# A gated cross-attention and mixture-of-experts kernel: router logits in fp32, w1 loaded earlier, w2 through four stages, first expert tiles reordered

### What does this kernel compute?

```python
# x (8,512,256), ctx (8,512,192); E=8 experts, H=1024, K=2
def xattn(q, kv):                                  # 4 heads of 64
    attn = softmax(heads(q @ Wq.T) @ heads(kv @ Wk.T).T / 8)
    return merge(attn @ heads(kv @ Wv.T)) @ Wo.T + bo
def ffn(x):
    logits = ln(x, rls, rlb) @ router_w.T + router_b
    topw, topi = top_k(softmax(logits), 2); topw /= topw.sum(-1)
    expert_e = gelu(ln(x, els_e, elb_e) @ w1_e.T + b1_e) @ w2_e.T + b2_e
    return sum over the two chosen e of topw * expert_e(x)
x = x + tanh(g_xattn) * xattn(layernorm(x), ctx)
x = x + tanh(g_ffn) * ffn(layernorm(x))
```

### Which lines change?

The router logits are computed from one fp32 copy of the turned rows, with fp32 weights, in place of three fp16 products; POOL and VectorE no longer split those rows. Batch 0 takes four pieces of w1 and batches 1 to 6 two each, so that the last batch has none; every second piece is scaled on ScalarE. w2 uses four stage buffers, the two new ones in space that attention leaves and that the hidden layer uses later; five of its sixteen low halves are made on POOL. The order of the first five tiles against the last side steps and w2 splits is new, and ScalarE makes the high half of the hidden rows for tiles 0 to 5 (before: 1 and 2). The routing steps stand about one unit earlier in each batch.

```diff
-SCALAR_HIGH = (1, 2)
+SCALAR_HIGH = range(6)
+TURNED_EARLY = 4
-                   "zT0": 9.5, "zT1": 10, "v0": 10.5, "v1": 11.5, "logits": 12, "prefix": 15.5}
+                   "zT0": 9.5, "zT1": 10, "v0": 10.5, "logits": 11, "v1": 11.5, "prefix": 15}
-        W2_FIRST_UNIT = 5
+        W2_AT = {0: 0, 1: 1, 2: 2, 3: 3, 5: 4, 6: 5, 7: 6, 8: 7, 9: 8, 10: 9, 12: 10}
+        W2_ON_POOL = (1, 3, 6, 8, 13)
+        stages = stage + [late[:, 0:1024], late[:, 1024:2048]]
+        def w1_pieces(b):
+            return range(0, 4) if b == 0 else range(2 * b + 2, 2 * b + 4) if b < B - 1 else ()
...
 # SyncE, load_w2(n)
-                    sp.wait_ge(w2_lo_done, n - 1)
+                elif n == 2:
+                    sp.wait_ge(side_mm, 16 * (B - 2) + BOTH.index("xT1") + 1)
+                elif n == 3:
+                    sp.wait_ge(side_mm, 16 * (B - 1) + POST.index("oT1") + 1)
+                else:
+                    before = max(m for m in range(n) if w2_stage(m) == w2_stage(n))
+                    sp.wait_ge(*low_done(before))
...
 # POOL
+            def w2_low(n):
+                pool.wait_ge(w2_scaled, W2_ON_POOL.index(n) + 1)
+                pool.tensor_tensor(w2_piece(n, 1), stages[w2_stage(n)][:, :], w2_piece(n, 0), ALU.subtract).then_inc(w2_pool_done, 1)
+            residual(B - 2)
+            w2_low(W2_ON_POOL[0])
+            w2_low(W2_ON_POOL[1])
+            scale_of_z(B - 2)
+            w2_low(W2_ON_POOL[2])
+            scatter(B - 3)
+            w2_low(W2_ON_POOL[3])
             residual(B - 1)
-            scatter(B - 2)
+            scatter(B - 2, (0,))
+            w2_low(W2_ON_POOL[4])
+            scatter_rest(B - 2)
...
 # ScalarE
-                if step.turned:
-                    act.activation({"xT": xT_hi, "zT": zrT_hi}[step.kind][:, c, :], src, ACT.Copy).then_inc(turned_hi, 1)
+                elif step.kind == "zT":
+                    act.activation(zrT[:, c, :], src, ACT.Copy).then_inc(zT_copied, 1)
+                if n in W2_ON_POOL:
+                    act.activation(held[:, :], held[:, :], ACT.Copy, scale=W_SCALE).then_inc(w2_scaled, 1)
+            w2_high(AFTER_EVEN)
             act.wait_ge(tables, 1)
             rows_high(0)
             side(LAST["oT0"], B - 1, last)
             side(LAST["oT1"], B - 1, last)
-            w2_high(AFTER_EVEN)
             w2_high(AFTER_EVEN + 1)
-            rows_high(1)
-            gelus(0)
             w2_high(AFTER_EVEN + 2)
             w2_high(AFTER_EVEN + 3)
+            rows_high(1)
+            act.wait_ge(w2_lo_done, low_done(PIECES - 2)[1])
+            gelus(0)
+            hidden_high(0)
+            w2_high(AFTER_EVEN + 4)
+            gelus(1)
             normalise_z(B - 1, range(NT_TOK))
...
 # TensorE
-                            pairs += three(zrT_hi[:, k, toks], zrT_lo[:, k, toks], rw_hi[:, k, :], rw_lo[:, k, :])
+                        last = products(dst[:, j * E:(j + 1) * E], [(zrT[:, k, toks], rw_sc[:, k, :]) for k in range(DC)])
...
             rows_turn(0, 0)
-            finish("oT0", "oT1", "out0", "out1")
+            finish("oT0", "oT1")
+            rows_turn(1, 1)
             hidden(0, expert_of(0))
-            rows_turn(1, 1)
+            finish("out0", "out1")
             hidden(1, expert_of(1))
-            finish("zT0", "zT1")
             rows_turn(2, 0)
             back(0, expert_of(0), 0)
+            finish("zT0", "zT1")
+            hidden(2, expert_of(2))
             finish("logits")
-            hidden(2, expert_of(2))
-            finish("prefix")
-            pe.wait_ge(side_done, OWN_STEPS - 1)
             rows_turn(3, 1)
             back(1, expert_of(1), 1)
+            finish("prefix")
             hidden(3, expert_of(3))
+            pe.wait_ge(side_done, OWN_STEPS - 1)
             rows_turn(4, 0)
...
 # VectorE
             rows_split(0, 0, expert_of(0))
             finish("oT0", "oT1")
+            rows_affine(1, 1, expert_of(1))
             w2_low(AFTER_EVEN)
             w2_low(AFTER_EVEN + 1)
+            w2_low(AFTER_EVEN + 3)
+            rows_low(1)
             finish("out0", "out1")
...
             split_hidden(0, 0)
-            w2_low(AFTER_EVEN + 2)
-            w2_low(AFTER_EVEN + 3)
-            finish("zT0", "zT1")
             w2_low(AFTER_EVEN + 4)
             rows_split(2, 0, expert_of(2))
+            split_hidden(1, 1)
+            finish_rows(0, 0, expert_of(0))
             finish("logits")
             for n in range(12):
                 routing(B - 1, n)
-            finish_rows(0, 0, expert_of(0))
-            split_hidden(1, 1)
+            rows_split(3, 1, expert_of(3))
             for n in range(12, 17):
                 routing(B - 1, n)
             finish("prefix")
-            rows_split(3, 1, expert_of(3))
-            plan_mixed()
             split_hidden(2, 0)
             finish_rows(1, 1, expert_of(1))
             rows_split(4, 0, expert_of(4))
+            plan_mixed()
             split_hidden(3, 1)
```

More of the change, by code:

```diff
@@ L132, in build @@
         oT_lo = late[:, 3584:4096].bitcast(F16).rearrange("p (c s) -> p c s", c=DC)
-        zrT_hi = late[:, 4096:4608].bitcast(F16).rearrange("p (c s) -> p c s", c=DC)
-        zrT_lo = late[:, 4608:5120].bitcast(F16).rearrange("p (c s) -> p c s", c=DC)
+        zrT = late[:, 4096:5120].rearrange("p (c s) -> p c s", c=DC)
         x2 = late[:, 5120:6144].rearrange("p (j d) -> p j d", j=NT_TOK)
@@ L239, in build @@
         rows_ready, rows_sent = sem("rows_ready"), sem("rows_sent")
-        stage_scaled, stage_hi, stage_lo = sem("stage_scaled"), sem("stage_hi"), sem("stage_lo")
+        stage_scaled, stage_hi, stage_lo = [sem(f"stage_scaled{i}") for i in range(2)], sem("stage_hi"), sem("stage_lo")
         w2_hi_done, w2_lo_done = sem("w2_hi_done"), sem("w2_lo_done")
+        w2_in = [sem(f"w2_in{i}") for i in range(4)]
+        w2_scaled, w2_pool_done = sem("w2_scaled"), sem("w2_pool_done")
         pads_ready, pads_sent, tables = sem("pads_ready"), sem("pads_sent"), sem("tables")
@@ L284, in __init__, with numbered @@
                 self.kind, self.half = name.rstrip("01"), int(name[-1]) if name[-1].isdigit() else 0
                 self.bank_before, self.needs = bank_before, needs
-        def numbered(names, n0, turned0, own0, hi0, kinds=TURNED):
-            steps, turned, own, hi, at = [], turned0, own0, hi0, {}
+        def numbered(names, n0, own0, hi0, xT0, zT0):
+            steps, hi, at = [], hi0, {}
+            count = {"xT": xT0, "zT": zT0, "own": own0}
             for i, name in enumerate(names):
-                is_turned = name.rstrip("01") in kinds
+                kind = name.rstrip("01")
+                of = kind if kind in FREED_BY else "own"
@@ L293, in numbered @@
                 before = steps[i - 2] if i > 1 else None
[L294 to L299, removed]
@@ L300, in numbered @@
-            return steps
-        FIRST = numbered(["k0", "k1", "xT0", "xT1", "q0", "q1", "v0", "v1"], 0, 0, 0, 0)
-        LAST = {step.name: step for step in numbered(POST, 16 * B - 8, TURNED_STEPS, OWN_STEPS - 8, 8 * B - 2, ())}
+                bank_before = (FREED_BY.get(before.kind, side_done), before.k + 1) if before else (side_done, own0 - 1 + i)
+                at[name] = (READY_BY.get(kind, side_done), count[of] + 1)
+                steps.append(Step(name, i % 2, n0 + i, count[of], hi, bank_before, at.get(NEEDS.get(name))))
@@ L307, in steps_of @@
+                count[of] += 1
+                hi += kind in ("oT", "k", "q", "v")
+            return steps
+        FIRST = numbered(["k0", "k1", "xT0", "xT1", "q0", "q1", "v0", "v1"], 0, 0, 0, 0, 0)
+        LAST = {step.name: step for step in numbered(POST, 16 * B - 8, OWN_STEPS - 6, 8 * B - 2, TURNED_STEPS, 2 * B - 2)}
         def steps_of(b):
-            if isinstance(b, int) and b == 0:
-                return numbered(PRE, 8, 2, 6, 6)
-            names = POST if isinstance(b, int) and b == B - 1 else BOTH
@@ L313, in steps_of @@
-            return numbered(names, b * 16, b * 4, b * 12, b * 8 + 4)
+            if b == 0:
+                return numbered(PRE, 8, 6, 6, 2, 0)
+            return numbered(POST if b == B - 1 else BOTH, b * 16, b * 12, b * 8 + 4, b * 2 + 2, b * 2 - 2)
         def wait(eng, s, n):
@@ L383, in is_single, with turned_early @@
             return isinstance(j, int) and j < SINGLE_TILES
+        def turned_early(j):
+            return isinstance(j, int) and j < TURNED_EARLY
         def scalar_takes_high(j):
@@ L394, in build, with w2_stage, w2_loads_before, low_done @@
         assert (EARLY_TILES, SINGLE_TILES) == (5, 3) and PIECES - AFTER_EVEN == 5
-        W2_FIRST_UNIT = 5
-        assert W2_FIRST_UNIT + AFTER_EVEN <= UNITS
+        W2_AT = {0: 0, 1: 1, 2: 2, 3: 3, 5: 4, 6: 5, 7: 6, 8: 7, 9: 8, 10: 9, 12: 10}
+        W2_ON_POOL = (1, 3, 6, 8, 13)
+        assert sorted(W2_AT.values()) == list(range(AFTER_EVEN))
+        stages = stage + [late[:, 0:1024], late[:, 1024:2048]]
+        def w2_stage(n):
```

(168 more changed lines are left out.)

70 lines of the change are left out of this document (31 added, 39 removed).

### What did one profiled run look like?

The page is one execution under the profiler, slowest core; times in us unless marked ns, Lnnn a source line. Parts: engine busy times, 40 slices in busy tenths (PEclk is TensorE's granted clock), DMA queues, the critical chain, the costliest instruction groups (busy, mean ns, idle before and its releaser), DMA issues.

```text
span 826.1 us, 22790 instructions
## 1 busy us (share of the span) xinstructions
PE 721.2 (87%) x7172; PEld 586.0 (71%) x7173; DVE 621.2 (75%) x1519; ACT 439.2 (53%) x873; POOL 374.8 (45%) x339
## 2 busy tenths in 40 slices
PE   3799989898988986656879899999999999999993
PEld 1367767666666665444668789877898989999983
DVE  3488898989898988885588877656777777777771
ACT  3388878788888874743634233333333333333330
POOL 4264656979697878405053233211213422233332
PEclk9699999999999998757999999999999999999997
DMA  7533526373727172655253232222265323233322
GB/s 181 140 82 119 143 83 168 110 192 100 204 84 205 48 206 97 186 171 171 81 169 66 41 52 47 50 35 41 35 185 115 54 48 51 42 47 51 51 27 27
DMA packets 67567, 82.71 MB, mean 100 GB/s; under 512 B 7072, under 2 KB 61600, under 8 KB 67296
## 3 DMA queue, kind: packets, MB, share of 16 engines
q1 hardware_dynamic: 53968, 63.44, 27.7%
q0 software_dynamic: 13520, 18.23, 13.0%
HBM read 44.25 MB, written 29.00 MB: 89 GB/s over the span
## 4 chain that ended last, share of the span: by engine, by line
PE 60%; DVE 17%; ACT 7%; DMA 6%; issue 6%; POOL 2%; DVEq 1%; SPq 0%; ACTq 0%; POOLq 0%
PE psum L945 52%; PE psum L1029 4%; DVE arena L1388 3%; DVE neg_max L1515 2%; PE psum L969 2%; DMA stage<-in_w2T 2%; DMA rows_r<-expert_rows 2%; ACT arena L816 2%; PE psum L1094 1%; DVE arena L1415 1%; DVE late L1561 1%; DMA acc_rows<-v_y,y_idx 1%; ACT rows_w L786 1%; DVE v_z L1544 1%; ACT rows_b L786 1%
## 5 line engine op out<-in xcount | busy, mean ns | idle before, releaser
L945 PE MATMUL psum<-v_z,w_hi 128*128 128x256 f16 (+1 forms) x1280 | 205.3, 266 | 10.4 <-ACT late L882 6.2
L945 PE MATMUL psum<-arena,late 128*128 x1728 | 196.1, 274 | 7.2 <-DVE v_y L1587 2.7
L882 ACT ACTIVATE late<-psum,b_s 128x256 f32<-128x256 f32 (+1 forms) x320 | 124.5, 452 | 146.5 <-PE psum L945 146.0
L945 PEld LDWEIGHTS psum<-arena,late 128*128 128x128 f16 x1728 | 169.4, 98 | 28.3 <-issue 8.1
L945 PE MATMUL psum<-v_z,w_lo 128*128 128x256 f16 (+1 forms) x640 | 169.5, 265 | 0.0
L945 PEld LDWEIGHTS psum<-v_z,w_hi 128*128 x1280 | 115.7, 99 | 32.2 <-issue 12.5
L729 POOL DMA_INDIRECT out<-v_y,y_idx x40 | 63.9, 1597 | 147.4 <-DVE v_y L1587 105.8
L729 POOL DMA_INDIRECT acc_rows<-v_y,y_idx x32 | 51.8, 1618 | 158.4 <-DVE v_y L1587 141.5
L816 ACT ACTIVATE arena<-psum,neg_max 128x512 f32<-128x512 f32 x128 | 88.7, 693 | 30.9 <-DVE neg_max L1515 30.3
L1561 DVE TENSOR_TENSOR late<-late 128x512 f16<-128x512 f32 x144 | 99.3, 693 | 4.7
L1388 DVE TENSOR_TENSOR arena<-psum,arena 128x512 f16<-128x512 f32 x128 | 87.3, 682 | 11.0 <-ACT arena L830 10.8
(11 more groups left out here) (229 smaller groups left out, 1154.2 us busy)
## 6 DMA issues: line engine op xcount, KB each, us to landing
arena<-arena SPq DMA_DIRECT2D x96, 128.0 KB, 2.4
rows_r<-expert_rows SPq DMA_DIRECT2D x32, 260.0 KB
stage<-in_w1T SPq DMA_DIRECT2D x16, 512.0 KB
stage<-in_w2T SPq DMA_DIRECT2D x16, 512.0 KB
arena<-in_x SPq DMA_DIRECT2D x8, 512.0 KB, 4.3
late<-in_x SPq DMA_DIRECT2D x8, 512.0 KB, 5.1
acc_rows<-late SPq DMA_DIRECT2D x8, 512.0 KB, 2.9
arena<-in_ctxT SPq DMA_DIRECT2D x8, 384.0 KB, 5.5
```

The source lines that it names most:

```text
L882: last = act.activation(hid[:, m, cols], bank_h[m][:, cols], ACT.Gelu, bias=b1_s[:, bass.ds(e * HC + 2 * m + i, 1)], scale=1.0 / W_SCALE)
L945: last = pe.matmul(dst, a, b_, start=start and i == 0, stop=stop and i == len(pairs) - 1)
```

### How long did it take before?

| | before |
|---|---|
| median of 3 runs | 830.94 us (828.13 to 831.98) |
| profiled execution, its own time | 827.84 us |
| its span | 826.1 us |
| granted TensorE clock, mean | 0.948 |
| PE busy | 721.2 us (87%) |
| VectorE (DVE) busy | 621.2 us (75%) |
| ScalarE (ACT) busy | 439.2 us (53%) |
| GpSimd (POOL) busy | 374.8 us (45%) |
| chain that ended last | PE 60%, DVE 17%, ACT 7%, DMA 6%, issue 6% |

### What was expected?

It took PE and VectorE to bound the first seven batches, VectorE the last, and PE after 440 us. Gains of 1 + 8 + 6 + 3 = 18 us, less 2 for new orders, gave 831 less 16 = 815 us, range 803 to 826.

### What happened to the run time?

Slower: a run takes 2.9% more time than it did.

The changed kernel takes 853.74 us (852.42 to 854.03), the kernel before beside it 829.54 us: a ratio of 1.029, 95% interval 1.025 to 1.034. The profiled execution took 853.7 us, its span is 852.0.

What follows compares the result with a forecast made beforehand.

Steps and rivals of the forecast that it cites:

- the seven batches before the last: Balanced attention batches: PE and VectorE set the pace and keep their work, so 2 us gained together, less 1 in batch 0.
- the added weights in batch 0: Batch 0, first attention batch: two more pieces of w1 there give perhaps 1 us of the gain back.
- a gain of 8: Last attention batch, 48 us: w2 loads hide, VectorE holds it at 35.4 us, with some waits 40: 8 us gained.
- four stage buffers hide the w2 loads: Last attention batch: 12 of 18 us of w2 loads on the chain hide with four stages and earlier first loads.
- the stretch after attention: The 70 us after the last batch: later z chain and sooner weights remove a w2 wait of about 6 us.
- a w2 wait: Behind the last batch, ahead of the first back product: a w2 load on the chain, about 6 us removed.
- the clock: Last batch and the stretch after it, 118 us together: a higher clock gives back perhaps 3 us.
- the new orders: Later z chain and new orders between in-order engines: should lose 2 us of the summed 18 us gain.
- The rival: First GELU waits for last split but one; sixth tile's row load late: about 10 us each, 835 us; slower: 0.06.

### Why was the prediction wrong?

**The main cause.** The kernel lost 24 us (853.7 against 829.5) because work of the first seven batches was put in new places in queues that run in order. With two orders put back, that of SyncE's loads in the first two batches and the places of the routing steps, and every piece of the new work kept, the kernel took 829.2 us, 0.997 of the kernel before (0.994 to 1.000). Putting back only SyncE's order gave 846.6 us, and only the places of the routing steps 839.6 us. Of the 35.2 us that these seven batches lost, the two orders gave back 24.9; 10.3 stayed, and gains elsewhere hide them.

**The step that failed: the seven batches before the last, "PE and VectorE set the pace there and keep their work, so I allow these batches 2 us together".** Less 1 us for the added weights in batch 0, I forecast a gain of 1 us for the seven batches before the last, and they lost 35.2. The reasoning weighed busy times: about 71.5 us of 80 on two engines, and 67.6 on a third, which at most gets a little more. It did not ask who waits when an operation moves. Three engines were 84 to 90% busy, and the waits that came were hardly made up; the diff moved the logits in front of v1 and a tiny exponential in front of other work, and I read both lines without following them. Three waits made the loss:

- ScalarE stood 2.21 us in each batch before a 0.2 us exponential (of the gap between the two chosen router logits), until VectorE had finished the routing steps it needs. With that moved one unit later the batch fell from 42.65 to 40.9 us.
- The logits, 1.85 us on TensorE in fp32, stood in front of v1, the second half of the next v projection, and ScalarE waited 2.58 us for it (0.78 before). With the logits in one fp16 product (0.34 us) the batch fell to 41.35 us and the kernel to 844.5. With the fp32 logits kept and all routing in its old place the batch was 39.7 us, against 39.5 before. So in the new place the type cost 1.3 us a batch, against one fp16 product, and in the old one some 0.2, against three.
- SyncE waited in line for a stage buffer of w1, with the next batch's context load behind it, and ScalarE waited 4.6 us for w1 and 5.3 us for the context. With those loads reordered batches 0 and 1 fell from 90.6 to 80.1 us; before they took 72.0.

The Trainium skill, "TensorE: Matmul & The Clock Gate", "Architectural detail: the array is 16× 32×32, not 1× 128×128", says that ScalarE and VectorE take their instructions strictly first in, first out. The trace agrees: the softmax exponential behind the gap's, whose inputs do not depend on the gap, started 4.47 us after the one before it, and 2.07 us after it once the gap stood one unit later.

**The second step that failed: "a gain of 8" in the last batch.** The batch gained 0.2 us (63.5 to 63.3), and 1.4 with both orders put back. VectorE's busy time there did fall, from 53.7 to 50.2 us, and the batch did not follow: I had taken VectorE's load as the bound and its operations' lengths as fixed. One w2 split (the low half of a piece of w2, made on VectorE) that takes 1.22 us took 6.02, while POOL made a w2 split and added the residual, and ScalarE waited 5.62 us behind it; in the kernel before, beside the residual add alone, one took 3.11. With both orders put back and w2's splits all on VectorE again it took 2.97 us, and the last batch 60.4 us in place of 62.1, although VectorE had four splits more to do in it. Moving work from VectorE to POOL did not shorten the batch. In batch 6 the same residual add, now in line right behind the scatter of rows, met a routing step and stretched it from 0.19 to about 3 us.

The premise that four stage buffers hide the w2 loads, worth 12 us of chain in this batch, failed too. In this batch ScalarE waited 5.6 us for w2 loads in the changed kernel, in two waits of 2.63 and 2.92, and 7.0 us before, in seven. With both orders put back and all splits on VectorE, w2 loads still made 10.3 of some 60 us of the chain there, against 12.4 of 64 before. The trace of the changed kernel shows them standing in SyncE's queue behind a store and a load that waited 13.6 us for VectorE and 9.7 us for ScalarE. What another order of these would give is open.

**The step that held: the stretch after attention.** I summed 6 us for a w2 wait here, and 3 for the clock less 2 for the new orders over this stretch and the last batch together, so 6 to 7 in all. It gained 7.3 us (456.2 to 448.9 us from the last normalisation to the end), and about as much, 7.1, with the early orders put back. The split into those terms was not tested, and some of the closeness is luck: in the six variants measured, whose programs differ little or not at all here, the end took 447.1 to 451.4 us.

**The rival was aimed at the wrong place.** My way to a slower kernel was the first GELU and the sixth tile's rows, both behind attention, where time was in fact gained (the first GELU began 11.6 us behind the last normalisation, 19.7 before). It came to 835 us; the real loss lay where I had declared next to nothing to change.

Still open: what remains of batches 0 to 2 with both orders put back, 6.9 us. Batch 0 lost 4.6 of them, nearly all in the one unit where ScalarE waits 3.15 us for w1; whether a place or the added pieces of w1 cost that was not separated. Batch 2 lost 1.8, but in the variant with all of w2 on VectorE, the same program up to there, it lost 0.1 and batch 0 lost 6.3 with a wait of 4.17 us: how the 6.9 us are shared out differs from one execution to the next.

### What carries over to other kernels?

When a diff moves a small operation within an in-order queue, follow it: find what it waits for and what stands behind it, and price the wait, not the operation (0.2 us cost 1.7 us in every batch). A change of type and a change of place should be priced together, since the longer product was nearly free here in its old place and cost most of its excess (1.3 of 1.5 us) in front of a consumer. Before moving work to POOL to relieve VectorE, look at which two-input VectorE operations will run beside it.

### What did the runs show of the hardware that was not expected?

In several places VectorE operations whose two inputs both lie in SBUF hardly advanced while POOL ran a tensor operation with two inputs: 0.19 us became 3.04 beside an add of 2.38 us, and 1.22 us became 6.02 beside two operations of together 4.4 us. By the profile both began 0.5 to 0.6 us before POOL's operation did. Once it went the other way: in the changed kernel three such splits in a row kept their 1.22 us, and the POOL subtraction beside them took 4.45 us in place of 2.13. The row maximum, which reads PSUM alone, took its usual 0.68 us beside a POOL subtraction, and routing steps beside POOL's indirect row transfers kept their 0.19 us. The Trainium skill, "GPSIMD Engine Reference", "1. Specifications", says that POOL's interfaces are shared with VectorE and contend with VectorE instructions that have two such inputs; the traces agree, and show how long one such operation can be held: 4.8 us.

The router's product, 512 tokens by 8 logits, took 1.85 us in fp32, where one fp16 product took 0.34 us and three took about 0.75.
